# One block for cross attention and first-layer routing, with each batch routed between the rounding blocks of later batches

## What was changed

Both blocks become one, with no barrier between them. On VectorE, rounding blocks 0 to 7 are interleaved with the routing steps of earlier batches and with shared pieces; TensorE and ScalarE follow the same weave. Rounding blocks 6 and 7 are done by VectorE alone; the exponent masks are made in place. Routing uses one transposing bank (7) and one bank for logits and places (4) in place of two of each, and the shared expert's first down piece uses bank 5. The scatters stay in order on GpSimd, behind the first six rounding blocks. In the new order pieces 14 to 31 of the shared expert come after the last place matmuls; before, pieces 21 to 31 did, and piece 20 just ahead of them. The weights of the shared expert and of the first experts are loaded later, when the buffers whose memory they take are free. The rest of the kernel is unchanged.

```diff
 
         if self.layer == 0:
-            return (5, 6), (7, 6)
+            return (5, 6), (5 if self.routing else 7, 6)
         return ((5, 5), (5, 5)) if u < self.lean else (((5, 0)[u % 2], (6, 1)[u % 2]), (3, 7))
 
     def tensor(self, pe, u, piece, xT, xT_in, arrived):
             c, (o, w) = piece, self.parts[piece]
             if c == 0:
                 pe.wait_ge(xT_in, arrived)
+                if self.layer == 0 and self.routing and u:
+                    pe.wait_ge(self.summed, 2 * u)
                 if self.layer and u:
                     if u <= self.lean:
                         pe.wait_ge(self.summed, 2 * u + 1)
...
+                clear(range(TB))
+                store_values(range(4))
+                sp.wait_ge(scaled, 5)
+                shared.load_gate_up(sp)
+                store_values(range(4, VALUES))
+                sp.wait_ge(scaled, 7)
+                sp.wait_ge(valued, TB)
+                shared.load_down(sp)
+                store_batch(0)
+                clear(range(TB, 2 * TB))
+                store_batch(1)
+                clear(range(2 * TB, NT))
+                sp.wait_ge(quantised, 2 * B)
+                sp.wait_ge(quantised_b, SHARED_BY_POOL)
+                sp.wait_ge(product, NT)
+                for i in range(2):
+                    sp.wait_ge(value_stored[i], 8 * VALUES)
+                experts.preload(sp, 0)
+                store_batch(2)
+                experts.preload(sp, 1)
+                store_batch(3)
                 for i in range(TB):
                     sp.wait_ge(row_stored[i], 16 * B)
                     if i % 2 == 0:
                         sp.wait_ge(unit_stored[i // 2], 16 * (NT - KEPT) // TB)
+                sp.wait_ge(listed, 32 + 32 * NT)
...
+                for i in range(SHARED_BY_POOL):
+
+                    pool.wait_ge(lifted, i + 1)
+                    if i % 2 and i >= 5:
+                        pool.wait_ge(x_turned, TB * (i // 2 - 1))
+                    nc.gpsimd.tensor_tensor(quantised_to(i)[:, HALF:], t[:, i % 3, HALF:], tb[:, i % 3, HALF:],
+                                            ALU.subtract).then_inc(quantised_b, 1)
+
+                pool.wait_ge(listed, 32)
...
 
+                act.wait_ge(gram_ready, 1)
+                nc.scalar.copy(pg.gram[:], bank[4][:]).then_inc(gram_copied, 1)
+                act.wait_ge(scale_ready, 1)
+                multiply_scale(0)
+                multiply_scale(1)
+                multiply_scale(2)
+                copy_values(0)
+                copy_values(1)
+                multiply_scale(3)
+                copy_values(2)
+                copy_values(3)
+                copy_qxT(0)
+                multiply_scale(4)
+                copy_values(4)
+                copy_values(5)
                 root(0)
-                copies(range(TB))
+                multiply_scale(5)
+                copy_values(6)
+                copy_values(7)
+                copy_qxT(1)
+                multiply_scale(6)
+                copy_xnT(0)
                 take_logits(0)
-                for b in range(B):
-                    for p in range(SPACING):
-                        piece(b * SPACING + p)
-                        if p == 0 and b:
-                            take_logits(b)
-                        if p == 2 and b + 1 < B:
-                            root(b + 1)
-                        if p == 4:
-                            act.wait_ge(shifted, b + 1)
-                            nc.scalar.activation(value[:], value[:], ACT.Exp)
-                            nc.scalar.activation(top[:], top[:], ACT.Exp).then_inc(exp_ready, 1)
-                            if b + 1 < B:
-                                copies(range(TB * b + TB, TB * b + TB + 2))
-                        if p == 5 and b + 1 < B:
-                            copies(range(TB * b + TB + 2, TB * b + 2 * TB))
-                for g in range(B * SPACING, UNITS0 * STEP):
+                root(1)
+                piece(0)
+                piece(1)
+                exponents(0)
+                multiply_scale(7)
+                piece(2)
+                piece(3)
+                copy_qxT(2)
+                copy_xnT(1)
+                take_logits(1)
+                root(2)
+                piece(4)
+                piece(5)
+                exponents(1)
+                piece(8)
+                piece(9)
+                copy_qxT(3)
+                copy_xnT(2)
+                take_logits(2)
+                root(3)
+                piece(10)
+                piece(11)
+                piece(12)
+                exponents(2)
+                copy_xnT(3)
+                take_logits(3)
+                piece(13)
+                exponents(3)
+                for g in range(16, UNITS0 * STEP):
                     piece(g)
...
+                def quantise(i):
+
+
+                    own = HALF if i < SHARED_BY_POOL else TB * D
+                    v.wait_ge(scaled, i + 1)
+                    bits = tb[:, i % 3, :].bitcast(mybir.dt.uint16)
+                    x_link(nc.vector.tensor_scalar(bits, bits, EXPONENT_BITS, None, ALU.bitwise_and))
+                    x_link(nc.vector.tensor_scalar(tb[:, i % 3], tb[:, i % 3], MIN_NORMAL, SNAP, ALU.max, ALU.mult))
+                    nc.vector.tensor_tensor(t[:, i % 3, :], t[:, i % 3, :], tb[:, i % 3], ALU.add).then_inc(lifted, 1)
+                    v.wait_ge(lifted, i + 1)
+                    if i % 2 and i >= 5:
+                        v.wait_ge(x_turned, TB * (i // 2 - 1))
+                    nc.vector.tensor_tensor(quantised_to(i)[:, 0:own], t[:, i % 3, 0:own], tb[:, i % 3, 0:own],
+                                            ALU.subtract).then_inc(quantised, 1)
...
+                def taken_by(b):
+                    rank(b)
+                    choose()
+                    count_choices()
+
+                def weights_of(b):
+                    shift(b)
+                    weigh_places(b)
+                    pick_places()
+
+                def piece(g):
+                    shared.vector(v, g // STEP, g % STEP)
+
...
+                quantise(0)
+                quantise(1)
+                quantise(2)
+                add(0)
+                measure(0)
+                quantise(3)
+                v.wait_ge(valued, VALUES)
+                normalise(0)
+                add(1)
+                measure(1)
+                quantise(4)
+                taken_by(0)
+                piece(0)
+                piece(1)
+                weights_of(0)
+                quantise(5)
+                piece(2)
+                piece(3)
+                normalise(1)
+                add(2)
+                measure(2)
+                find_slots(0)
+                piece(4)
+                piece(5)
+                quantise(6)
+                taken_by(1)
+                piece(6)
+                piece(7)
+                weights_of(1)
+                quantise(7)
+                piece(8)
+                piece(9)
+                normalise(2)
+                add(3)
+                measure(3)
+                find_slots(1)
+                piece(10)
+                piece(11)
+                taken_by(2)
+                piece(12)
+                weights_of(2)
+                normalise(3)
+                find_slots(2)
+                taken_by(3)
+                piece(13)
+                weights_of(3)
+                piece(14)
+                piece(15)
+                find_slots(3)
+                for g in range(16, UNITS0 * STEP):
+                    piece(g)
+
...
+                def turn(n):
+                    pe.wait_ge(normed, n + 1)
+                    if n:
+                        pe.wait_ge(copied, n)
+                    else:
+                        pe.wait_ge(value_copied, VALUES)
+                    for k in range(KC):
+                        last = nc.tensor.transpose(bank[7][:, k * P:(k + 1) * P], rxh[:, n % TB, k * P:(k + 1) * P],
+                                                   pg.ident)
+                    last.then_inc(turned, 1)
+
+                def choose(n):
+                    pe.wait_ge(copied, n + 1)
+                    b = n // TB
+                    if n % TB == 0:
+                        if b:
+                            pe.wait_ge(logits_copied, b)
+                            pe.wait_ge(weighed, b)
+                        else:
+                            pe.wait_ge(router_in, 16)
+                    u, cols = in_unit(n)
+                    for k in range(KC):
+                        last = nc.tensor.matmul(bank[4][:, n % TB * E:(n % TB + 1) * E], xnT[:, u, k, cols],
+                                                router[:, k, :], start=(k == 0), stop=(k == KC - 1))
+                    if n % TB == TB - 1:
+                        last.then_inc(routed, 1)
+
+                def score(b):
+                    turn(TB * b)
+                    for n in range(TB * b, TB * b + TB - 1):
```

(171 more changed lines are left out.)

510 lines of the change are left out of this document (141 added, 369 removed).

## The computation

```python
x = x + xattn0(layernorm(x), ctx)        # both sides rounded to fp8 with one scale each, then a 512x512x512 product per batch, plus mask
x = x + ffn0(layernorm(x))               # 64 experts, top 6, 64 places per expert, plus a shared expert (704 wide)
x = x + xattn1(layernorm(x), ctx)
x = x + ffn1(layernorm(x))               # 16 experts, top 4, plus a shared expert
# fp8 rounding: scale = 448 / max|a| over the whole tensor; q = (a * scale).astype(float8_e4m3fn); a' = q / scale
# routing of ffn0: logits = xn @ gate_w.T; six largest; a token's place in its expert is the count of earlier tokens that chose it
```

## The kernel as it stood

| what | before |
|---|---|
| median of 3 runs | 1561.36 us (1559.73 to 1562.81) |
| profiled execution: time, span | 1560.31 us, 1558.1 us |
| scale of the fp8 rounding ready, first scaling on ScalarE starts | 51.2 us |
| last add of cross attention ends | 125.2 us |
| first shared piece starts on TensorE | 142.5 us |
| place matmuls of batches 0 and 3 | 157.3 and 250.6 us |
| list scatters on GpSimd: first starts, last ends | 173.3 and 298.4 us |
| last shared piece of this stage ends on TensorE | 295.9 us |
| GpSimd's first instruction of the experts' block | 307.8 us |
| first matmul of the experts' block | 315.0 us |
| TensorE busy from 150 to 300 us | 139.3 of 150 us, granted clock 0.98 to 1.00 |

### Its profile

The page is one execution under the profiler, slowest core; times in us unless marked ns, Lnnn a source line. Parts: engine busy times, 40 slices in busy tenths (PEclk is TensorE's granted clock), DMA queues, the critical chain, the costliest instruction groups (busy, mean ns, idle before and its releaser), DMA issues. The chain is left out here.

```text
span 1558.1 us, 18930 instructions
## 1 busy us (share of the span) xinstructions
PE 1323.0 (85%) x5775; PEld 808.7 (52%) x5775; DVE 512.6 (33%) x1357; ACT 390.1 (25%) x669; POOL 644.0 (41%) x607
## 2 busy tenths in 40 slices
PE   0257999589998999989259989999979999999996
PEld 0126666345455454554044547776645555555553
DVE  7875685001111111111171149766511111111111
ACT  3542331011111111111053221223013333333332
POOL 4230477523233333332244025256515455555553
PEclk9667999889999999999679999999989999999999
DMA  9039320069999999997353211126886565565544
GB/s 369 22 115 341 139 93 17 15 219 376 377 370 364 352 374 360 357 365 278 109 228 135 81 45 68 67 63 150 156 249 95 95 107 104 89 106 97 101 73 60
DMA packets 92607, 279.87 MB, mean 180 GB/s; under 512 B 26956, under 2 KB 29516, under 8 KB 78432
## 3 DMA queue, kind: packets, MB, share of 16 engines
q1 hardware_dynamic: 62032, 224.46, 40.7%
q0 software_dynamic: 30496, 54.43, 19.3%
HBM read 228.37 MB, written 54.74 MB: 182 GB/s over the span
## 5 line engine op out<-in xcount | busy, mean ns | idle before, releaser
L1412 PE MATMUL bank<-e_gate_up,x_res 128*128 x632 | 219.7, 491 | 2.8 <-ACT x_res L1460 2.8
L1377 POOL DMA_INDIRECT out<-x_res,e_entries x79 | 124.3, 1574 | 175.4 <-ACT x_res L1472 72.8
L1186 PE MATMUL bank<-e_gate_up,e_xT 128*64 128x352 f32 x1024 | 160.0, 465 | 0.7 <-ACT e_xT L1228 0.7
L1141 POOL DMA_INDIRECT total<-e_y,e_targets x64 | 91.8, 1435 | 158.1 <-ACT e_y L1237 148.3
L1434 PE MATMUL bank<-e_down,x_res 96*128 x316 | 150.4, 598 | 5.2 <-SPq L1358 3.4
L1412 PEld LDWEIGHTS bank<-e_gate_up,x_res 128*128 128x128 f32 x632 | 115.1, 192 | 67.8 <-issue 6.0
L740 POOL DMA_INDIRECT list<-r_entries,r_slots x96 | 94.5, 984 | 85.4 <-DVE r_entries L963 57.0
L1186 PEld LDWEIGHTS bank<-e_gate_up,e_xT 128*64 128x64 f32 x1024 | 82.1, 138 | 80.9 <-issue 50.6
L620 PE MATMUL bank<-s_down,s_hT 128*128 128x512 f32 (+2 forms) x256 | 120.7, 613 | 2.6 <-DVE s_hT L642 2.6
L1260 DVE TENSOR_TENSOR e_h<-e_silu,bank 128x352 f32<-128x352 f32 x32 | 16.7, 521 | 293.0 <-ACT e_silu L1232 293.0
L1302 POOL DMA_INDIRECT x_res<-rows,e_entries x79 | 82.4, 1044 | 49.1 <-issue 24.5
(11 more groups left out here) (280 smaller groups left out, 1932.8 us busy)
## 6 DMA issues: line engine op xcount, KB each, us to landing
e_gate_up<-in_gate_up SPq DMA_DIRECT2D x64, 1408.0 KB, 10.0
e_down<-in_down SPq DMA_DIRECT2D x32, 1024.0 KB, 12.8
e_down_rest<-in_down_rest SPq DMA_DIRECT2D x32, 384.0 KB, 16.7
e_gate_up<-in_gate_up SPq DMA_DIRECT2D x16, 768.0 KB, 16.0
total<-xa_zeros SPq DMA_DIRECT2D x32, 256.0 KB, 3.0
rows<-r_normed SPq DMA_DIRECT2D x32, 256.0 KB, 4.0
e_down<-in_down SPq DMA_DIRECT2D x16, 384.0 KB, 13.6
x_res<-in_x SPq DMA_DIRECT2D x4, 1024.0 KB
```

The source lines that it names most:

```text
L1141: nc.gpsimd.indirect_dma_start(out=dram[f"total0_{e}"], out_offset=bass.IndirectOffsetOnAxis(ap=targets[i][:, e:e + 1], axis=0), in_=y[i][ ...
L1186: last = nc.tensor.matmul(bank[half][r, 0:W], xT[:, k, r], gate_up[:, i, e, k, half * W:(half + 1) * W], start=(k == 0), stop=(k == KC - 1))
L1377: nc.gpsimd.indirect_dma_start(out=total, out_offset=bass.IndirectOffsetOnAxis(ap=entries[:, j, 0:1], axis=0), in_=y[j % 2], in_offset=Non ...
L1412: last = nc.tensor.matmul(bank[j % 2][:, 0:2 * W], xT[j % 2][:, k, :], gate_up[:, bass.ds(e * (KC * 2 * W) + k * 2 * W, 2 * W)], start=(k ...
```

## Timing with the edit

Run time went up by 1.1%.

The changed kernel takes 1576.07 us (median of 7 runs, 1569.68 to 1582.62), the kernel before 1559.6 us in the same runs: a ratio of 1.0114, with a 95% interval of 1.0083 to 1.0144. It is slower by 1.1%. The profiled execution of the changed kernel has a span of 1580.5 us and is one of its slower ones, so its distances to the profile before are some 6 us larger than those of the medians.

A forecast was written before the change was run, and what follows sets the result against it. TensorE was taken to set the stage's end: 119 + 123 us of serial chain = 242, + 76 of pieces = 318, gap about 12, experts near 331, 16 us later than before. Forecast 1577 us, range 1564 to 1590.

The forecast's parts named there:

- the chain: Serial wait of each batch over rounding, ranking, counting, weighing, adding and scoring; from 119 us it adds 123, ending at 242 us.
- the pieces behind it: Shared-expert pieces 14 to 31 on TensorE, behind the last place matmuls: 11.2 + 2 x 32.3 = 75.8 us.
- The first piece near 110 us, the first place matmuls near 119: Stage start on TensorE: without barrier and idle time, first shared piece near 110 us, first place matmuls near 119, not 157.
- 46, 51 and 26 us from batch to batch, the last place matmuls at 242: Steps between batches 0 to 1, 1 to 2 and 2 to 3: 46, 51 and 26 us; 119 + 123 = 242.
- 76 us of pieces behind the last place matmuls: Shared-expert pieces 14 to 31 on TensorE: the stage ends 76 us after the last choices are counted, at 318 us.
- GpSimd's scatters end near 291 us and no longer count, and the gap ahead of the experts shrinks from 19 to 12 us: List scatters: second batch's entries near 200 us, end near 291; TensorE's gap ahead of the experts 19 to about 12 us.
- the start of the experts: First expert work after the stage: near 331 us instead of 315, 16 us later, with what follows unchanged.
- TensorE sets the end where the change acts: Kernel before: TensorE runs shared pieces almost without a gap from 142.5 to 295.9 us; GpSimd's scatters end beside it, at 298.4.

## Looking back

### Why the prediction was right

The prediction said slower, 1577 us within 1564 to 1590; it measured 1576.07. It came out right for the reason that it gave: each batch waits for a serial chain over TensorE and VectorE, and 18 pieces of the shared expert then stand behind the last batch. Two terms of its sum, the chain and the pieces behind it, were too small by 16 us together; a shorter gap ahead of the experts, time won back behind it, and a slow profiled execution made up for that.

- **The main cause.** In the new order, TensorE does pieces 6, 7 and 12 of the shared expert right behind the place matmuls of batches 1 and 2, and VectorE waits 8.8 + 4.9 and 7.1 us for them before it can weigh that batch and go on to the next; TensorE then waits 9.5 and 5.3 us for the next counts. With these three pieces put ahead of the place matmuls, and nothing else changed, the kernel took 1559.7 us, a ratio of 0.9995 (0.9967 to 1.0022) to the kernel before against 1.0114 (1.0083 to 1.0144) with the change as made; the steps from batch 1 to 2 and from 2 to 3 became 14.2 and 5.0 us shorter. A rounding block moved from ahead of a count to behind it, into a wait, made the step that it stood in 5.8 us shorter and brought the experts' start forward by 7.9 us without changing any engine's work. Both show that the order on the chain, not the amount of work, makes the loss.
- **Forecast: The first piece near 110 us, the first place matmuls near 119.** They came at 110.0 and 119.7 us (142.5 and 157.3 before). The start of the stage does gain 38 us from the missing barrier and the early routing of batch 0.
- **Forecast: 46, 51 and 26 us from batch to batch, the last place matmuls at 242.** They measured 47.8, 55.1 and 31.1 us, and 253.7: this term was too small by 12 us. The durations had been taken near full clock, but the clock fell in the gaps: pieces 6 and 7 took 13.8 us instead of 11.2 (12 were summed), piece 12 took 6.1 instead of 3.6 (4 were summed), and VectorE had the result of piece 12 only 7.0 us after the place matmuls. In the last step, scoring, from the first transpose to the ranking, took 9.1 us for 8, ranking and counting 8.5 for 8, and weighing and normalising 6.6 for 6. With TensorE's gaps filled with useless matmuls the granted clock from 150 to 265 us rose from 0.79 to 0.94, the step from batch 1 to 2 fell from 55.1 to 51.3 us, as forecast, and the last place matmuls came at 248.9.
- **Forecast: 76 us of pieces behind the last place matmuls.** It was 80.1: 2.3 us of low clock in the first two, and two waits of 0.9 us ahead of down pieces, which the trace of the kernel before shows too and the sum left out. TensorE ended at 333.8 us, 38 us later than before, where 22 were forecast.
- **Forecast: GpSimd's scatters end near 291 us and no longer count, and the gap ahead of the experts shrinks from 19 to 12 us.** They ended at 302.4 us, since the second batch's entries came at 207 us and not near 200 and the third's made GpSimd wait 3.3 us, but still 31 us before TensorE, and the gap was 8.1 us. The experts started 26.9 us later in the profiled execution, where 16 were forecast; of that, 4.5 us were won back behind it (the span grew by 22.4 us), 2 of them in the experts' stage (434.3 us for 436.3). Why, no run tells.
- **The total.** That 1577 met 1576 to a microsecond is partly luck: the start of the experts was 11 us too early in the forecast against this profile, 4.5 us came back later, and the profiled execution stands 6.4 us above the median of its kernel.
- **Forecast: TensorE sets the end where the change acts.** Only partly right for the kernel before. TensorE was busy 109 of 115 us there, but with the count done twice on VectorE (2.9 us a batch, 11.6 us in all) the experts started 10.0 us later and the time rose by 0.47% (0.20 to 0.73). Both engines bounded that stage together: VectorE's counts were ready 1.4 to 1.7 us before their use for three batches and 6.6 us for one. That did not hurt the forecast, since the chain was summed over both.
- **How the loss divides.** The place of the three pieces accounts for about 16 us (1576.07 to 1559.71), the whole loss. The clock's part overlaps with this and is known only as a lower bound: filling the gaps brought about 4 us of the medians (1576.07 to 1572.22, intervals that overlap; 7.4 us at the experts' start in the profiles), but left the scoring of the last batch at a granted clock of 0.60, and the filling itself held the last place matmuls back by 1.4 us. An estimate from those rows puts the clock at some 9 us. What the long tail of 18 pieces costs by itself stays open: with pieces 14 and 15 also put ahead of the last place matmuls the kernel took 1577.3 us, and a new wait of 4.6 us for a shared bank hid what this may have brought.

### What to carry to other kernels

When a step is woven into the instruction streams of several engines, write down the chain from one round's hand-over to the next over all engines, with everything that stands on it in program order; filler work belongs ahead of an engine's wait for the other, not between the answer and what the other engine does with it. An engine that is 95% busy does not show that its partner has slack: look at how long before its use each result was ready. Where a weave opens gaps on TensorE, count the work that follows a gap at half clock, for some 4 us at least; in one run here it was 13 us. And compare two profiles by the steps of the chain, since their starts can differ by microseconds that the edit did not make.

### What the runs showed of the hardware

In the changed kernel, waits of 15.3, 9.5, 7.0 and 5.3 us on TensorE were each followed by work at the slow level of its clock (1.2 of 2.4 GHz). The window behind the first wait (length, busy times of PE, PEld, DVE, ACT and POOL, granted clock, DMA share, GB/s):

```profile
167.00:171.00 4.00, 3.54 (x6) 1.69 (x7) 0.37 (x2) 0.00 (x0) 3.08 (x4) 0.50 0.03 1
```

The granted clock was 0.50 too from 222 to 226, 236 to 238 and 254 to 258 us, behind the other three. Two down pieces took 13.84 us, which take 11.15 us further on, and a piece of 16 matmuls 6.14 us instead of 3.6. The clock came back within the same run of pieces (the 96 matmuls from 267.47 us on take 21.13 us, as before). By the Trainium skill's page "TensorE: Matmul & The Clock Gate", section "HAM oscillation — how this bites in real kernels", waits inside a kernel throttle the array again and again; the trace agrees, with a granted clock of 0.79 from 150 to 265 us, and 0.94 with the gaps filled. Being busy again did not always bring the clock back soon: with the three pieces put ahead of the place matmuls, TensorE transposed and scored the last batch and did piece 13 from 213 to 226 us, busy 12.87 of 13 us, at a granted clock of 0.50.

VectorE can be held by a single instruction on GpSimd. Timelines of GpSimd and VectorE in the changed kernel:

```profile
83.98 3.05 POOL L583 TENSOR_TENSOR xa_qx<-xa_t,xa_tb 128x896 bf16<-128x896 f32 x1 [8.59 <-DVE xa_t L765]
```

```profile
85.21 0.17 DVE L108 RECIPROCAL r_rs<-r_sd 128x4 f32<-128x4 f32 x1
85.42 1.63 DVE L109 TENSOR_TENSOR r_tmp<-r_rs 128x4 f32<-128x4 f32 x1
87.08 0.16 DVE L110 TENSOR_TENSOR r_tmp<-r_tmp,r_var 128x4 f32<-128x4 f32 x1
```

A product of 4 columns, whose two inputs lie in SBUF, took 1.63 us instead of 0.16: it ended at 87.05 us, just after GpSimd's instruction (87.03). The reciprocal ahead of it, with one input, was not held (0.17 us). The next batch's product did the same: 0.98 us, ended at 132.05, GpSimd's instruction at 132.03. The Trainium skill's page "SBUF — State Buffer", section "SBUF: two separate sides", says that the two engines share a pair of ports that one of them holds for a whole instruction while the other is blocked, where VectorE's instruction has two inputs in SBUF and GpSimd's reads SBUF, or VectorE works in one of its two-port modes. The trace agrees with its 1.5 us of extra time. In the kernel before, the exponent mask, an instruction with one input, took 0.68 us alone and up to 2.38 us beside GpSimd's subtraction; that this is the two-port case, no row shows.
